# LayerNorm statistics for the router taken tile by tile inside the first attention, with GpSimd's powers there too

### What does this kernel compute?

```python
# x: (4, 1024, 256) f32, 4096 tokens; ctx: (4, 77, 256)
x = x + xattn0(layernorm(x), ctx, mask)     # 16 heads of 16, 77 keys
x = x + moe(layernorm(x))                   # the change acts on this layernorm
x = x + xattn1(layernorm(x), ctx)
x = x + ffn1(layernorm(x))                  # 256 -> 1024 -> 1024 -> 256, binary weights

def layernorm(x, eps=1e-5):
    m, v = x.mean(-1), x.var(-1)
    return (x - m) / sqrt(v + eps)

def moe(x):                                 # 32 experts, hidden 128
    scores = softmax(x @ Wg)
    weights, indices = top_k(scores, 4)
    # each expert: (silu(x W1[e]) * (x W3[e])) W2[e] for its tokens, times the weight
    # and a shared expert of hidden 256 for every token
```

### Which lines change?

The router's normaliser becomes a `TileNorm`: one bn_stats for each tile inside the first attention's VectorE body (tile t-4 in body t, the last tile in routing), bn_aggr by macro tile (`gather`) and GpSimd's power in the tail, by the table `TURNS` (numbers of the tail count from the end: -4 is behind tile 28's body, 0 behind body 32). Macro tiles 0 and 1 are done at -4, 2 at -3, 3 at -2, 4 at -1, 5 at 0, 6 at 1; macro tile 7 is gathered in routing and its power stands in the scatters of macro tile 1. Each macro tile has its own mean and rstd buffers. The last tail (second attention) is left as it was.

```diff
+    class TileNorm(Norm):
+        def __init__(self, st, sem):
+            self.st6 = space(st, "st6", [P, TILES, 6])
+            self.mv = [space(st, "mv", [P, MT, 2]) for _ in range(MACROS)]
+            self.rstd, self.var = ([space(st, n, [P, MT]) for _ in range(MACROS)] for n in ("rstd", "var"))
...
+        def tile_stats(self, dve, t, added):
+            if added:
+                dve.wait_ge(added, t + 1)
+                dve.sem_inc(self.held, 1)
+            dve.bn_stats(self.st6[:, ds(t, 1), :].rearrange("p o n -> p (o n)"), X[:, ds(t, 1), :]).then_inc(self.summed, 1)
+
+        def gather(self, dve, m):
+            dve.wait_ge(self.summed, (m + 1) * MT)
+            dve.sem_inc(self.held, 1)
+            for t in range(MT):
+                last = dve.bn_aggr(self.mv[m][:, t, :], self.st6[:, m * MT + t, :])
+            last.then_inc(self.var_ready, 1)
+
+        def power(self, pool, m):
+            pool.wait_ge(self.var_ready, m + 1)
+            pool.sem_inc(self.held, 1)
+            pool.tensor_scalar(self.var[m][:], self.mv[m][:, :, 1], EPS, None, ALU.add).then_inc(self.var_eps, 1)
+            pool.wait_ge(self.var_eps, m + 1)
+            pool.tensor_tensor(self.rstd[m][:], self.var[m][:], minus_half[:], ALU.pow).then_inc(self.rstd_ready, 1)
...
@@ attention, body of VectorE
                     if ok(t - 2):
                         norm(t - 2, u)
+                    if ok(t - 4):
+                        tail.tile_stats(dve, t - 4)
                     if ok(t + 1):
                         maximum(t + 1, 1 - u, 0)
...
     class RouteTail(Tail):
+        TURNS = {-4: (0, 1), -3: (2,), -2: (3,), -1: (4,), 0: (5,), 1: (6,)}
...
+        def tile_stats(self, dve, t):
+            self.norm.tile_stats(dve, t, self.added)
+
+        def gpsimd(self, pool, t):
+            for m in self.TURNS.get(t, ()):
+                self.norm.power(pool, m)
...
         def vector(self, dve, t):
-            self.statistics(dve, t)
+            for m in self.TURNS.get(t, ()):
+                self.norm.gather(dve, m)
+            if t == -2:
+                self.norm.apply(dve, 0, 0, self.XN, self.xn_ready)
...
@@ routing, GpSimd
                 pool.wait_ge(xn_ready, 1)
-                norm.power(pool, 2, 0)
                 kv.blanks(pool)
...
-                        if t == MT // 2 and m + 3 < MACROS:
-                            norm.power(pool, m + 3, 1 - u)
+                        if m == 1 and t == MT // 2:
+                            norm.power(pool, MACROS - 1)
...
@@ routing, VectorE
                     if m == 0:
                         apply(1, 1)
-                        norm.stats(dve, 2, 0)
+                        norm.tile_stats(dve, TILES - 1, None)
+                        norm.gather(dve, MACROS - 1)
                         gate(1, 1)
...
-                    if m + 3 < MACROS:
-                        norm.stats(dve, m + 3, 1 - u)
...
-        norm = Norm(moe, lambda n: nc.alloc_semaphore(f'route_{n}'))
+        norm = TileNorm(moe, lambda n: nc.alloc_semaphore(f'route_{n}'))
```

More of the change, by code:

```diff
@@ L212, in apply @@
             last.then_inc(ready, 1)
+    class TileNorm(Norm):
[3 more added lines that the diff above has]
+            self.rstd, self.var = ([space(st, n, [P, MT]) for _ in range(MACROS)] for n in ("rstd", "var"))
+            self.summed, self.var_ready, self.var_eps, self.rstd_ready, self.held = (
+                sem(n) for n in ("stats_summed", "var_ready", "var_eps", "rstd_ready", "held"))
+        def tile_stats(self, dve, t, added):
[15 more added lines that the diff above has]
+            pool.tensor_tensor(self.rstd[m][:], self.var[m][:], minus_half[:], ALU.pow).then_inc(self.rstd_ready, 1)
     def turn(pe, XN, psX):
@@ L1055, in sync @@
             pass
[L1057 to L1066, removed]
         def turn_first(self, pe):
@@ L1132, in __init__, with tile_stats, gpsimd, statistics @@
             self.x_hi, self.x_lo = sem("first_x_hi"), sem("first_x_lo")
+        def tile_stats(self, dve, t):
+            pass
+        def gpsimd(self, pool, t):
+            if t in (-3, -2):
+                self.norm.power(pool, t + 3, t + 3)
+        def statistics(self, dve, t):
+            if t in (-4, -3):
+                dve.wait_ge(self.added, (t + 5) * MT)
+                self.norm.stats(dve, t + 4, t + 4)
+            if t == -2:
+                self.norm.apply(dve, 0, 0, self.XN, self.xn_ready)
         def vector(self, dve, t):
@@ L1247, in apply @@
                         dve.wait_ge(rows_s, m - 1)
-                    norm.apply(dve, m, u, XC[m], xn_ready)
+                    norm.apply(dve, m, m, XC[m], xn_ready)
                 def gate(m, u):
```

### Where does the old version spend its time?

One profiled execution on the slowest core, in us unless ns is written; L12 is line 12 of the kernel. 1 busy time (PEld: TensorE's weight loads), 2 busy tenths in 40 slices (PEclk: granted clock), 3 DMA queues, 4 the chain that ended last, 5 costly groups with the idle time before them and its releaser, 6 DMA issues. The chain is left out here.

```text
span 1338.1 us, 27175 instructions
## 1 busy us (share of the span) xinstructions
PE 1172.7 (88%) x8528; PEld 811.7 (61%) x8528; DVE 768.7 (57%) x2032; ACT 522.1 (39%) x1049; POOL 434.1 (32%) x559
## 2 busy tenths in 40 slices
PE   7789999788867199999997187999989999999998
PEld 4367777555544178888886135878755455554554
DVE  4257777768754066667665783887872434334331
ACT  6545555333230035544542265565641222212221
POOL 5221111167777455655565261222110000000000
PEclk9889999889889599999999587999999999999999
DMA  8199100026247355565551940000000000000000
GB/s 181 30 312 392 43 1 2 21 88 120 91 168 266 128 175 161 154 180 158 155 161 51 360 151 12 2 1 1 2 0 1 16 17 17 1 16 16 16 16 16
DMA packets 100740, 123.77 MB, mean 92 GB/s; under 512 B 33984, under 2 KB 76051, under 8 KB 100631
## 3 DMA queue, kind: packets, MB, share of 16 engines
q1 hardware_dynamic: 86807, 87.98, 22.0%
q0 software_dynamic: 13824, 34.38, 7.2%
HBM read 61.78 MB, written 64.72 MB: 95 GB/s over the span
## 5 line engine op out<-in xcount | busy, mean ns | idle before, releaser
L1871 PE MATMUL psA<-H,B 128*128 128x512 f16 x1024 | 223.5, 379 | 0.0
L1798 DVE SCALAR_TENSOR_TENSOR H<-psA,H 128x512 f16<-128x512 f32 x128 | 88.3, 690 | 208.3 <-ACT H L1839 208.3
L1557 POOL DMA_INDIRECT y_rows<-YB,pair x160 | 155.6, 972 | 119.9 <-issue 62.2
L1839 ACT ACTIVATE H<-psA 128x512 f16<-128x512 f32 x128 | 76.4, 597 | 252.7 <-PE psA L1871 252.7
L1871 PEld LDWEIGHTS psA<-H,B 128*128 128x128 f16 x1024 | 100.2, 98 | 119.3
L1667 PE MATMUL psH<-W,XT 128*128 x640 | 166.2, 383 | 0.0
L1230 POOL DMA_INDIRECT x_rows<-XN,slot_s x128 | 130.3, 1018 | 45.1 <-issue 39.6
L871 ACT ACTIVATE PHT<-psT 128x512 f16<-128x512 f32 (+1 forms) x192 | 93.7, 521 | 121.7 <-PE psT L931 121.4
L812 DVE TENSOR_REDUCE mx<-psS 128x8 fp32r<-128x616 f32 x128 | 101.4, 794 | 52.0 <-PE psS L910 50.1
L819 DVE TENSOR_TENSOR PLT<-psT,PHT 128x512 f16<-128x512 f32 (+1 forms) x192 | 109.3, 595 | 24.1 <-ACT PHT L871 23.9
L1667 PEld LDWEIGHTS psH<-W,XT 128*128 128x128 f32 x640 | 110.1, 192 | 9.1 <-issue 0.6
(11 more groups left out here) (250 smaller groups left out, 2066.1 us busy)
## 6 DMA issues: line engine op xcount, KB each, us to landing
XG<-x_rows SPq DMA_DIRECT2D x160, 134.0 KB
y_rows<-zero_row SPq DMA_DIRECT2D x4, 4096.0 KB, 27.4
G<-y_rows SPq DMA_DIRECT2D x7, 2048.0 KB, 10.2
x_rows<-zero_row SPq DMA_DIRECT2D x33, 134.0 KB, 2.8
X<-in_x SPq DMA_DIRECT2D x8, 512.0 KB, 6.8
QT<-in_w SPq DMA_DIRECT2D x1, 4096.0 KB, 17.5
out_x<-OUT SPq DMA_DIRECT2D x8, 512.0 KB, 2.9
y_rows<-YB,pair POOLq DMA_INDIRECT x160
```

What stands on the lines that cost most here:

```text
L1557: pool.indirect_dma_start(y_rows[:, :], bass.IndirectOffsetOnAxis(ap=pair[u // HALF][:, u % HALF:u % HALF + 1], axis=0), YB[u][:], None, b ...
L1798: dve.scalar_tensor_tensor(out=H[layer][1][:, o], in0=psA[k % 4][:], scalar=0.0, in1=H[layer][0][:, o], op0=ALU.max, op1=ALU.subtract).the ...
L1871: last = pe.matmul(psA[k % 4][:], W[:, c, o * P:(o + 1) * P], src[part][:, c], start=n == 0, stop=n == 2 * n_in - 1)
```

### How long did it take before?

| | us |
|---|---|
| median of 3 runs | 1341.24 (1339.02 to 1343.14) |
| the profiled execution: its own time | 1339.84 |
| its span | 1338.1 |
| TensorE busy | 1172.7 (88%) |
| VectorE busy | 768.7 (57%) |
| ScalarE busy | 522.1 (39%) |
| GpSimd busy | 434.1 (32%) |
| 180 to 240 us (first attention): TensorE, VectorE, GpSimd busy of 60 | 57.25, 44.91, 11.99 |
| 350 to 370 us (routing): TensorE, VectorE, GpSimd busy of 20 | 16.71, 15.34, 16.05 |
| last scatter issued by GpSimd in routing, start | 455.60 |
| TensorE's first matmul of the experts, start, and idle before it (for a DMA) | 462.82, 31.11 |

### What happened to the run time?

About level: a run takes 0.19% more time than it did.

The changed kernel takes 1344.0 us (median of 42 runs, 1338.77 to 1347.67); the kernel before, run beside it, 1341.21 us (42 runs, 1338.64 to 1349.88). The ratio is 1.0019, 95% interval 1.0012 to 1.0027: slower by about 2.6 us by the ratio, 2.8 us by the medians.

What follows compares the result with a forecast made beforehand. GpSimd's row scatters were taken to bound routing and TensorE the first attention. Routing's -4.9 us and the attention's +6.3 us gave net +1.4, minus a little on VectorE's chain: 1342.0 us, range 1336.5 to 1347.5.

Steps and rivals of the forecast that it cites:

- the two opposing mechanisms: Routing gets 4.9 us shorter, while stalls and added work at the first attention's end cost 6.3 us; net +1.4 us.
- the powers' place in GpSimd's queue in the last tiles of the first attention: Powers 0 and 1, ahead of the copy of queries 30, stall TensorE 3.6 us; power 2 holds up queries 31 about 1.7.
- the time without a stall: Strongest way to clearly faster: powers stall no TensorE, only routing's 4.9 us and 1 us of tail count, about 1337.0 us.
- the second wait: End of the first attention: power 2 holds up the copy of queries 31, about 1.7 us.
- VectorE's part in the attention: One bn_stats a tile, about 0.35 us, costs nothing; one gather and two bn_stats at the end cost about 1 us.
- Routing, forecast 4.9 us shorter: Three later powers of 1.3 us leave GpSimd's scatter stream, 3.9 us; earlier slots of macro tile 2 give about 1 us.
- the powers of macro tiles 2 and 3 give nothing by leaving: In routing, GpSimd then just waits longer for macro tile 1's slots, where it idled 3.86 us already.
- the slots of macro tile 2 coming 1 us earlier: In routing, the slots of macro tile 2, which GpSimd awaited 1.17 us, come about 1 us earlier.

### Why was the prediction right?

The measured time lies in the forecast range, 2.0 us above the point of 1342.0 us, and the two opposing mechanisms were the right ones. Their sizes were less well met. The traces give +9.2 us in the attention and -3.6 in routing, together +5.6, where +6.3 and -4.9 were forecast, together +1.4; both errors go the same way. The medians are only 2.8 us apart, and a range of 5.5 us to either side could hold much of this, so the nearness of the point is in part luck. What each step came to:

- **Main cause of the outcome: the powers' place in GpSimd's queue in the last tiles of the first attention.** The forecast was that the powers of macro tiles 0 and 1, which wait for VectorE and stand ahead of the copy of queries for tile 30, would make TensorE wait 3.6 us, and that of macro tile 2 another 1.7 us. The changed kernel's trace has waits of 3.37 and 2.18 us, both ended by the copy of queries. With the powers put later and all else as in the change, the waits are gone and the kernel takes 1336.33 us instead of 1344.0; with the powers of the old kernel put one tile earlier, it goes from 1340.84 to 1351.26 us. The change is slower by 2.6 us (ratio 1.0019, 1.0012 to 1.0027) because this loss of 7.7 us outweighs what the rest gives, 4.5 us (1340.84 to 1336.33 us, ratio 0.9964, without the stalls). The forecast put the time without a stall at about 1337.0 us.
- **Left out of the sum: the clock behind the stall.** Behind 3.37 us without a matmul TensorE's granted clock was 0.50 for the stretch of 240 to 244 us, and from the start of tile 30's scores to the point where tile 31's could start it took 7.77 us (239.47 to 247.24) instead of 5.71 (235.87 to 241.58): 2.1 us. The two waits and this add up to 7.6 us, and putting the powers later gained 7.7. The 2.1 us are the larger part of the 2.9 us by which the attention's 9.2 us exceed the 6.3 of the sum. The rest is the second wait (2.18 us for 1.7) and the way from tile 31's scores to routing (23.70 us for 22.32 before, 1.4 us where 1 was put). The Trainium skill, page "TensorE: Matmul & The Clock Gate", section "Part 1: The HAM clock gate", says that the array falls to half rate when it has been idle and returns after a stretch of work; the trace agrees, with 1.22 us behind the wait for matmuls that took 0.71 us before.
- **VectorE's part in the attention, forecast as nothing on the way and 1 us at the end:** right. Over 50 us in the middle of the attention TensorE is busy 47.99 us with and without the bn_stats; VectorE's nine waits for scores fell from 5.7 to 2.5 us in sum, so the bn_stats went into them. The tail grew by 1.25 us, measured with the powers put later and again with all but two of them taken out of it.
- **Routing, forecast 4.9 us shorter:** 3.6 us in the changed kernel's trace, 5.3 us (198.92 to 193.58) with the powers in the attention put later. The mechanism is shown by the kernel with the powers back in their old places: its routing is 201.15 us long and its time 1342.22 us, though VectorE's statistics have left routing there too. A power was put at 1.3 us and takes 1.4 to 1.6 us of the scatter stream; from macro tile 2's first scatter to the last one the changed kernel saved 5.1 us, where 3.9 were summed for three powers. It was also right that the powers of macro tiles 2 and 3 give nothing by leaving: GpSimd's wait for the slots of macro tile 1 grew from 3.86 to 10.89 us.
- **Wrong term in it: the slots of macro tile 2 coming 1 us earlier.** Counted from the start of routing, GpSimd's first scatter that needs them came 1.5 us later than before (334.05 - 273.12 = 60.93 us against 323.31 - 263.90 = 59.41), and with the powers put later still 0.5 us later (59.88). The forecast took VectorE's chain to set this time. VectorE had less to do, but it then waited longer for TensorE, whose product psZ came late; TensorE's matmuls for the next layer's values, earlier in its stream, took 6.27 us instead of 3.66, at a lower granted clock (0.83 in the 20 us around them, where it had been 1.00). Timelines of TensorE and VectorE, two rows of the kernel before and two of the changed one:

```profile
291.10 3.66 PE L322 MATMUL psZ<-QT,ctxT 128*77 128x256 f32 x16
307.47 1.28 DVE L1323 TENSOR_TENSOR B<-B,psH 128x512 f32<-128x512 f32 x2 [3.93 <-PE psZ L1471]
...
301.28 6.27 PE L352 MATMUL psZ<-QT,ctxT 128*77 128x256 f32 x16
318.00 1.28 DVE L1368 TENSOR_TENSOR B<-B,psH 128x512 f32<-128x512 f32 x2 [6.12 <-PE psZ L1515]
```

What lowered the clock there was not tried.

Over all 44 executions of the changed kernel with a trace, the time goes from 1338.8 us at a mean granted clock of 0.946 to 1347.7 us at 0.936, and the longer times go by and large with the lower clocks. How much of this scatter comes from the half clock behind the stall was not separated.

### What carries over to other kernels?

Before moving work to an idle engine, ask what stands behind it in that engine's queue: an instruction that waits for a late producer holds up everything after it, here a copy of 0.4 us that TensorE needed, and 7.7 us were lost for a gain of 4.5. Put the waiting work behind the last thing that others need, as the kernel with the later powers does (1336.33 us against 1340.84). And in a stage bound by one engine's stream, only what leaves the stream behind its last wait for someone else counts; what leaves ahead of it lengthens the wait.

### What did the hardware show that was not expected?

Single scatters of GpSimd take 2.0 to 2.9 us instead of 0.97. In all five traces each of these stands beside a VectorE instruction of 2.22 us with two inputs in SBUF, or beside a run of ten short ones. Kernel before, timelines of GpSimd and VectorE:

```profile
363.83 2.86 POOL L1230 DMA_INDIRECT x_rows<-XN,slot_s  x1 [0.30 <-issue]
...
389.16 2.11 POOL L1230 DMA_INDIRECT x_rows<-XN,slot_s  x1 [0.30 <-issue]
...
362.95 2.89 DVE L351 TENSOR_TENSOR QT<-QT,head_of_pair 128x204 f32<-128x204 f32 x10
...
388.20 2.22 DVE L403 SCALAR_TENSOR_TENSOR V<-QT,v_scale,V 128x1920 f16<-128x1920 f32 x1 [2.42 <-ACT V L395]
```

Both scatters end 0.85 us after the VectorE work does (366.69 and 365.84; 391.27 and 390.42). The Trainium skill, page "SBUF — State Buffer", section "SBUF: two separate sides", says that the two engines share a port pair which one of them holds for a whole instruction, and that GpSimd can't write the descriptors of its DMAs while VectorE runs an operation in a 2-port mode. Of a VectorE operation with two SBUF inputs it says only that it contends with a GpSimd operation that reads SBUF. The traces fit a lock of this kind: in the changed kernel a scatter of 2.92 us ends at 392.43, 0.84 us after the same VectorE instruction (389.37 + 2.22). But the run of ten does not always do it: in the changed kernel it ran from 369.98 for 2.89 us, and the scatters beside it took only 1.13 and 1.10 us. No experiment took the VectorE instructions away, so the cause is not shown.

The clock did not fall behind every stall: behind 2.18 us without a matmul it stayed whole, behind 3.37, 3.41 and 3.60 us it was halved. No run changed the length of the wait alone.
